# Attention with a separate maximum pass: two-bank maximum units, single-bank scores, and row copies of its own for the maximum pass

### Which function is being tuned?

```python
# attention: B=4, S=1024, HIDDEN=128, HEADS=16, HEAD=8
q = split_heads(_tlin(x, w_q, s_q, b_q))
k = split_heads(_tlin(x, w_k, s_k, b_k))
v = split_heads(_tlin(x, w_v, s_v, b_v))
scores = jnp.einsum('bhqd,bhkd->bhqk', q, k) / jnp.sqrt(jnp.float32(HEAD))
attn = jax.nn.softmax(scores, axis=-1)
ctx = jnp.einsum('bhqk,bhkd->bhqd', attn, v)
x = _layernorm(x + _tlin(ctx, w_o, s_o, b_o))
# feed-forward: 8 experts of 512, the best 2 of each of the 4096 tokens
logits = xt @ Wr + br
pr, idx = jax.lax.top_k(logits, 2)
w = jax.nn.softmax(pr, axis=-1)
y = sum over experts of (silu(xt @ W1 + b1) * (xt @ W2 + b2)) @ W3 + b3, weighted
x = _layernorm(x + y)
```

### What was edited?

The score banks and the maximum banks change places: a maximum unit now has two banks (128 queries against 1024 keys), filled by two matmuls of 64 rows from partitions 0 to 63 and 64 to 127, and reduced in one instruction, and the four heads' scores of a step go one by one through two single banks. The 64 rows hold eight of the nine products of parts. They are read from copies `q_max` and `k_max` of their own, which lie where W1 and W2 are kept later, so these are loaded when the maximum pass is over. Joining of two half maxima falls away. The work that VectorE does between blocks is spread over two places a step instead of four.

```diff
 V_BUFS = 3
-MAX_BLOCKS = GH * (HALF // P) * 2
+MAX_BLOCKS = GH * (HALF // P)
...
+        q_max = [w1[:, n * 4:(n + 1) * 4, :].rearrange("p e f -> p (e f)").bitcast(BF16).rearrange(
+            "p (n x) -> p n x", n=2) for n in range(2)]
+        k_max = [wb[:, n * 2:n * 2 + 2, :].rearrange("p e f -> p (e f)")[:, 0:GH * HALF // 2].bitcast(BF16) for n in range(2)]
...
+        def load_max_q(eng, grp, slot, half):
+
+            b, g = grp // GROUPS, grp % GROUPS
+            heads = bass.ds(g * GH, GH)
+            for side in (0, 64):
+                eng.dma_start(q_max[slot][side:side + 48, half, :],
+                              q_dram[bass.ds(b, 1), 0:2, :, half, heads, :].rearrange("b i d h q -> (b i d) (h q)").unsqueeze(1)
+                              .to_broadcast([2 * D, PARTS, GH * HALF])).then_inc(max_in[slot], 16)
+                eng.dma_start(q_max[slot][side + 48:side + 64, half, :],
+                              q_dram[bass.ds(b, 1), 2, :, half, heads, :].rearrange("b d h q -> (b d) (h q)").unsqueeze(1)
+                              .to_broadcast([D, 2, GH * HALF])).then_inc(max_in[slot], 16)
+
+        def load_max_k(eng, grp, slot):
+
+            b, g = grp // GROUPS, grp % GROUPS
+            heads = bass.ds(g * GH, GH)
+            for n in range(2):
+                for i in range(2):
+                    at = n * 64 + i * PARTS * D
+                    eng.dma_start(k_max[slot][at:at + PARTS * D, :],
+                                  k_dram[bass.ds(b, 1), :, :, n, heads, :].rearrange("b d j h t -> (b d j) (h t)")
+                                  ).then_inc(max_in[slot], 16)
+                at = n * 64 + 48
+                eng.dma_start(k_max[slot][at:at + 2 * D, :],
+                              k_dram[bass.ds(b, 1), :, 0:2, n, heads, :].rearrange("b d j h t -> (b d) j (h t)")
+                              ).then_inc(max_in[slot], 16)
+
...
             load_rows(0, 0, 2)
-            load_rows(1, 1, 2)
             sp.dma_start(x_all[:, :, :], x.rearrange("(t p) h -> p t h", p=P)).then_inc(s["ld_x"], 16)
             store_parts(2, parts_first[2])
             load_max(0, 0, 0)
-            sp.dma_start(w1[:, :, :], W1.rearrange("e d f -> d e f")).then_inc(s["ld_ffn"], 16)
-            sp.dma_start(wb[:, :, 0:DFF], W2.rearrange("e d f -> d e f")).then_inc(s["ld_ffn"], 16)
-            for n, b in enumerate((b1, b2)):
-                sp.dma_start(wb[:, :, DFF + n * FC:DFF + (n + 1) * FC], b).then_inc(s["ld_ffn"], 16)
-            sp.dma_start(wb[:, :, DFF + 2 * FC:WB], b3.unsqueeze(0).to_broadcast([P, E, HID])).then_inc(s["ld_ffn"], 16)
+            load_max_q(sp, 1, 1, 0)
+            load_max_q(sp, 1, 1, 1)
+            load_max_k(sp, 1, 1)
+            load_rows(1, 1, 2)
 
             def macro(m, rows, proj, more):
                 load_max(4 * m + 1, 0, 1)
+                if rows:
+                    load_max_rows(2 * m + 2, 0, 4 * m + 2, m + LEAD if proj else 2 * B)
                 load_max(4 * m + 2, 1, 0)
                 if rows:
 
-                    sp.wait_ge(score_ready[1], (4 * m + 2) * KT)
+                    sp.wait_ge(score_ready[1], (4 * m + 2) * KT * 2)
                     load_rows(2 * m + 2, 0, m + LEAD if proj else 2 * B)
                 load_max(4 * m + 3, 1, 1)
+                if rows:
+                    load_max_rows(2 * m + 3, 1, 4 * m + 4, m + LEAD if proj else 2 * B)
...
+            sp.wait_ge(s["max_ready"], 4 * MACROS * MAX_BLOCKS)
+            sp.dma_start(w1[:, :, :], W1.rearrange("e d f -> d e f")).then_inc(s["ld_ffn"], 16)
+            sp.dma_start(wb[:, :, 0:DFF], W2.rearrange("e d f -> d e f")).then_inc(s["ld_ffn"], 16)
...
             def max_block(u, slot, half, i):
 
-                r, n = i // 2, i % 2
-                h, q = r // 4, r * P
+                h, q = i // 4, i * P
                 pe.wait_ge(s["max_done"], u * MAX_BLOCKS + i + 1)
-                nc.tensor.matmul(block_ps[n][:, :], q_rows[slot][0:ROWS, half, q:q + P],
-                                 k_rows[slot][0:ROWS, h, n * HALF:(n + 1) * HALF],
-                                 start=True, stop=True).then_inc(s["max_ready"], 1)
+                for n in range(2):
+                    ins = nc.tensor.matmul(blk[i % 2][:, n, :], q_max[slot][n * 64:(n + 1) * 64, half, q:q + P],
+                                           k_max[slot][n * 64:(n + 1) * 64, h * HALF:(h + 1) * HALF], start=True, stop=True)
+                ins.then_inc(s["max_ready"], 1)
 
...
-                pe.wait_ge(exp_done[pr], u * KT + kt + 1)
-                for hh in range(2):
-                    h = 2 * pr + hh
-                    ins = nc.tensor.matmul(score[pr][:, hh, :], k_rows[slot][:, h, kt * P:(kt + 1) * P],
-                                           q_rows[slot][:, half, h * HALF:(h + 1) * HALF], start=True, stop=True)
-                ins.then_inc(score_ready[pr], 1)
+            def scores(u, kt, h, slot, half):
+                pe.wait_ge(exp_done[h % 2], (u * KT + kt) * 2 + h // 2 + 1)
+                nc.tensor.matmul(score[h % 2][:, :], k_rows[slot][:, kt // 4, h * HALF + kt % 4 * P:h * HALF + (kt % 4 + 1) * P],
+                                 q_rows[slot][:, half, h * HALF:(h + 1) * HALF], start=True,
+                                 stop=True).then_inc(score_ready[h % 2], 1)
 
             def weigh(u, kt, slot):
 
                 if kt == 0:
                     pe.wait_ge(s["ctx_ready"], u + 1)
                 for pr in range(2):
-                    pe.wait_ge(exp_done[pr], u * KT + kt + 2)
+                    pe.wait_ge(exp_done[pr], (u * KT + kt + 1) * 2 + 1)
...
 
                     for kt in range(KT):
                         if kt == KT // 2 and half == 0 and not (last and uu == 2):
-                            pe.wait_ge(rows_ready[1 - slot], (m + 1 + slot) * ROWS_DMAS * 16)
-                        max_blocks(block_plan[kt][:1])
+                            pe.wait_ge(max_in[1 - slot], (m + 1 + slot) * MAX_DMAS * 16)
+                        if kt == 0 and half == 0:
+                            pe.wait_ge(rows_ready[slot], (m + 1) * ROWS_DMAS * 16)
                         if kt == 0:
                             pe.wait_ge(s["max_rows"], (u + 1) * 16)
                         scores(u, kt, 0, slot, half)
-                        max_blocks(block_plan[kt][1:2])
                         scores(u, kt, 1, slot, half)
+                        max_blocks(block_plan[kt][:1])
                         if kt == 1 and epi and not (first and uu == 0):
                             epi_ranks(e - 1, (uu - 1) % 4, misc, e)
-                        max_blocks(block_plan[kt][2:3])
+                        scores(u, kt, 2, slot, half)
                         if kt == 1 and half == 0:
                             pe.wait_ge(v_ready[slot], m + 1)
                         if kt > 0:
                             weigh(u, kt - 1, slot)
                         elif not (opening and uu == 0):
                             weigh(u - 1, KT - 1, (uu - 1) // 2 % 2)
-                        max_blocks(block_plan[kt][3:])
+                        scores(u, kt, 3, slot, half)
+                        max_blocks(block_plan[kt][1:])
...
-                            if kt == 2 and pr == 1 and proj:
+                        for h in range(GH):
+                            if kt == 2 and h == 2 and proj:
                                 act.wait_ge(s["part_steps"], p * PART_STEPS)
                                 keep_qk(p)
                             n = u * KT + kt
-                            act.wait_ge(score_ready[pr], n + 1)
-                            if not (opening and uu == 0 and kt < 2):
+                            act.wait_ge(score_ready[h % 2], n * 2 + h // 2 + 1)
+                            if h == 0 and not (opening and uu == 0 and kt < 2):
                                 act.wait_ge(s["pv_done"], n - 1)
-                            nc.scalar.activation(probs[:, kt % 2, 2 * pr:2 * pr + 2, :], score[pr][:, :, :],
-                                                 ACT.Exp, scale=SCALE).then_inc(exp_done[pr], 1)
+                            nc.scalar.activation(probs[:, kt % 2, h, :], score[h % 2][:, :],
+                                                 ACT.Exp, scale=SCALE).then_inc(exp_done[h % 2], 1)
                         if kt == 0 and not (opening and uu == 0):
...
             def max_of_block(u, i, odd):
                 dve.wait_ge(s["max_ready"], u * MAX_BLOCKS + i + 1)
-                nc.vector.tensor_reduce(block_max[:, odd, i % 2, i // 2:i // 2 + 1], block_ps[i % 2][:, :], AX.X,
+                nc.vector.tensor_reduce(block_max[:, odd, i:i + 1], blk[i % 2][:, :, :].rearrange("p n k -> p (n k)"), AX.X,
                                         ALU.max).then_inc(s["max_done"], 1)
-
...
-                            between(kt, n, uu, u, e, p, has_next, proj, epi, first, m, opening)
+                            for at in (2 * n, 2 * n + 1):
```

(84 more changed lines are left out.)

16 lines of the change are left out of this document (6 added, 10 removed).

### What does the profiler show before the change?

One profiled execution on the slowest core, in us unless ns is written; L12 is line 12 of the kernel. 1 busy time (PEld: TensorE's weight loads), 2 busy tenths in 40 slices (PEclk: granted clock), 3 DMA queues, 4 the chain that ended last, 5 costly groups with the idle time before them and its releaser, 6 DMA issues.

```text
span 1217.5 us, 24639 instructions
## 1 busy us (share of the span) xinstructions
PE 1070.6 (88%) x6468; PEld 475.7 (39%) x6469; DVE 914.6 (75%) x2499; ACT 691.4 (57%) x1069; POOL 356.3 (29%) x755
## 2 busy tenths in 40 slices
PE   3589999999999999899999989999984399999970
PEld 1022222222333333233332222232233399999960
DVE  3578888888888889688888868888737366666656
ACT  1016666666666766566666656666762255555534
POOL 5001101011333433233332222332235233333335
PEclk8559999999999999899999989999985599999985
DMA  4740111102012011101202010110020344444436
GB/s 117 173 157 1 40 37 40 40 12 65 6 45 77 13 45 40 44 5 44 70 11 44 7 44 7 42 46 8 18 67 13 108 154 158 160 156 162 157 119 174
DMA packets 65444, 83.02 MB, mean 68 GB/s; under 512 B 11984, under 2 KB 46544, under 8 KB 64208
## 3 DMA queue, kind: packets, MB, share of 16 engines
q1 hardware_dynamic: 59424, 72.39, 20.8%
q0 software_dynamic: 4496, 9.52, 2.4%
q10 hardware_dynamic: 1440, 0.14, 0.1%
HBM read 39.31 MB, written 18.43 MB: 47 GB/s over the span
## 4 chain that ended last, share of the span: by engine, by line
PE 79%; DVE 9%; issue 3%; DMA 3%; SPq 2%; POOL 2%; ACT 0%; POOLq 0%; DVEq 0%; ACTq 0%
PE block_ps L412 22%; PE acc L437 20%; PE score L426 15%; PE score L594 10%; DVE block_max L802 6%; PE block_ps L602 3%; PE acc L602 2%; PE misc L445 1%; PE misc L403 1%; DMA k_mem<-k_dram 1%; POOL sum_scale L1310 1%; DMA ctx_all<-in_xT 1%; PE misc L454 0%; PE misc L419 0%; PE misc L404 0%
## 5 line engine op out<-in xcount | busy, mean ns | idle before, releaser
L802 DVE TENSOR_REDUCE block_max<-block_ps 128x1 f32<-128x512 f32 x1024 | 664.6, 683 | 141.4 <-PE block_ps L412 129.4
L695 ACT ACTIVATE probs<-score 128x1024 f32<-128x1024 f32 x512 | 502.4, 1022 | 302.4 <-PE score L426 301.9
L412 PE MATMUL block_ps<-k_mem,q_mem 72*128 72x512 bf16 x1024 | 392.5, 400 | 46.9 <-DMA k_mem<-k_dram 23.4
L426 PE MATMUL score<-q_mem,k_mem 75*128 75x512 bf16 x1024 | 308.3, 383 | 0.3 <-ACT probs L695 0.2
L437 PE MATMUL acc<-probs,v_grp 128*9 128x512 f32 x2048 | 272.0, 603 | 0.4 <-ACT probs L695 0.4
L412 PEld LDWEIGHTS block_ps<-k_mem,q_mem 72*128 72x128 bf16 x1024 | 95.6, 99 | 448.4 <-DVE block_max L802 406.6
L426 PEld LDWEIGHTS score<-q_mem,k_mem 75*128 75x128 bf16 x1024 | 100.8, 99 | 81.1 <-ACT probs L695 6.5
L594 PE MATMUL score<-xT_s,k_mem 128*128 128x128 f32 x960 | 122.3, 279 | 4.2 <-DVE xT_s L1045 2.0
L594 PEld LDWEIGHTS score<-xT_s,k_mem 128*128 128x128 f32 x960 | 114.8, 195 | 7.0 <-ACT k_mem L723 6.3
L1295 POOL DMA_INDIRECT y_disp<-y_s,dest_s x72 | 68.6, 953 | 156.8 <-DVE y_s L1064 132.3
L728 ACT ACTIVATE probs<-score,k_mem 128x128 f32<-128x128 f32 x192 | 54.7, 368 | 71.1 <-PE score L594 71.1
(11 more groups left out here) (243 smaller groups left out, 901.6 us busy)
## 6 DMA issues: line engine op xcount, KB each, us to landing
k_mem<-wb SPq DMA_DIRECT2D x48, 324.0 KB
q_mem<-q_dram SPq DMA_DIRECT2D x32, 288.0 KB
k_mem<-k_dram SPq DMA_DIRECT2D x48, 192.0 KB
q_mem<-wb SPq DMA_DIRECT2D x24, 324.0 KB
x_s<-x_disp SPq DMA_DIRECT2D x72, 65.0 KB
ctx_all<-y_disp SPq DMA_DIRECT2D x16, 256.0 KB, 4.1
q_dram<-parts SPq DMA_DIRECT2D x18, 128.0 KB, 2.4
k_dram<-parts SPq DMA_DIRECT2D x18, 128.0 KB, 2.3
```

Source lines behind the costliest of these rows:

```text
L412: nc.tensor.matmul(block_ps[n][:, :], q_rows[slot][0:ROWS, half, q:q + P], k_rows[slot][0:ROWS, h, n * HALF:(n + 1) * HALF], start=True, s ...
L426: ins = nc.tensor.matmul(score[pr][:, hh, :], k_rows[slot][:, h, kt * P:(kt + 1) * P], q_rows[slot][:, half, h * HALF:(h + 1) * HALF], sta ...
L695: nc.scalar.activation(probs[:, kt % 2, 2 * pr:2 * pr + 2, :], score[pr][:, :, :], ACT.Exp, scale=SCALE).then_inc(exp_done[pr], 1)
L802: nc.vector.tensor_reduce(block_max[:, odd, i % 2, i // 2:i // 2 + 1], block_ps[i % 2][:, :], AX.X, ALU.max).then_inc(s["max_done"], 1)
```

### What were the times without the change?

| | |
|---|---|
| median of 3 runs | 1218.0 us (1216.97 to 1222.34) |
| the profiled execution, its span | 1219.33 us, 1217.5 us |
| PE, DVE, ACT, POOL busy | 1070.6, 914.6, 691.4, 356.3 us |
| attention (115 to 880 us) on PE: block maxima, scores, weighing | 347.4, 284.4, 250.8 us |
| mean granted clock of TensorE | 0.923 |

### What did the forecast say?

The prediction took a ScalarE-TensorE loop of about 2.9 us as the bound: 742 us for 256 steps, plus waits of 60, 36 and 24 us and 20 us of copies, an 882 us stage, 54 us more; 1266 us, 1215 to 1300.

### What happened to the run time?

The kernel now needs 12.4% more time.

The changed kernel takes 1369.8 us (median of 4 runs, 1365.3 to 1374.5); the kernel before takes 1217.5 us beside it. The ratio is 1.124, with a 95% interval of 1.119 to 1.129: 152 us slower. The profiled execution spans 1363.5 us, against 1217.5 us.

What follows compares the result with a forecast made beforehand.

Steps and rivals of the forecast that it cites:

- The direction, and where the loss arises: Attention stage: slower (chance 0.72), through waits at coarser hand-overs for routing, placing and kept values; stage 54 us more.
- the three waits: Attention stage: rank matmuls 2.5 us in 24 units, projection 3 us in 12, ScalarE for kept values 1.2 us in 20.
- The losses at the hand-overs: Attention stage, steps 0 to 2: waits cost 60 us at rank matmuls, 36 us at projection, 24 us at ScalarE.
- The gain from the shorter loop: ScalarE-TensorE loop through two single score banks: about 2.9 us a step, 256 steps 742 us, against 828 us with everything included.
- ScalarE's copies: Attention stage: the copies now lie in the loop of ScalarE and TensorE and cost 20 us.
- The start and the end: Outside the attention stage: a few microseconds less at the start, from larger units and later expert loads; expert stage itself stays.
- The way to the other side, about 1160 us,: Attention stage: TensorE and VectorE run far enough ahead to hide the waits, only the shorter loop counts; faster 0.2.

### Why the time rose by 152 us, and why the forecast fell short

The main cause of the slowdown is that the epilogue's hand-overs between VectorE, GpSimd and TensorE came later in the step, so that TensorE, which takes its list in order, waited for them in the middle of the score loop, and then often ran at half its clock for a while: in 21 of the 22 units with a wait of about 2 us ahead of the rank matmuls (`chosen` times `before`, a token's place in its expert), a group of weighing matmuls in that step or the next was slow, up to 1.90 us instead of 1.05. With the banks, the pairs of 64-row matmuls, the row copies and the loads all as changed, and only VectorE's small steps placed earlier and the matmuls that read them later, the kernel took 1238.4 us instead of 1369.8 us: 131 of the 152 us. With only VectorE's hand-overs made as coarse in the kernel before, that kernel took 1299.0 us instead of 1219.1 us: 80 us more.

The prediction was 1266 us, 1215 to 1300 us, slower. Point by point:

- **The direction, and where the loss arises: right.** It was forecast that routing would end behind a 1.2 us maximum, so that the rank matmuls hold up the third score; that the projection would wait for a placing behind the last maximum; and that ScalarE would wait for the kept values. The trace after shows the three waits: 42.8 us of TensorE ahead of 21 rank matmuls, 2.04 us each (forecast 2.5); 18.5 us ahead of the projection, 1.59 to 1.85 us in 11 units (forecast 3); 24.3 us of ScalarE in 18 units, 1.35 each (forecast 1.2). Moving the rank matmuls behind the fourth score, nothing else, gave back 80 us.
- **The losses at the hand-overs: right in size, but by luck.** 120 us were entered for the three waits. With only these hand-overs mended, as above, the stage took 848.9 us instead of 975.6, so they had cost 127 us. But the three waits came to only 86 us in the trace, as two of the three were shorter than forecast. They were entered at their length alone, with no term for a lower clock behind them, and the clock fits the other 41 us. Behind the waits TensorE's granted clock fell from 2.4 to 1.2 GHz: the weighing behind the rank matmuls took 1.90 us instead of 1.05 in the unit looked at, over 300 to 700 us the mean granted clock was 0.85 where it had been 0.99, and TensorE was at 1.2 GHz for 188 us of the stage, against 23 us before. With TensorE kept busy through the first wait by matmuls of no use, the time fell by 23 us, although these lasted 0.7 us a unit too long; without that excess it would be about 40 us (23 us and 0.7 us in each of 23 units; an estimate). A hint was in the trace of before, behind a longer wait: at 495.5 us, where TensorE had waited 3.38 us, the weighing took 1.90 us too.

```profile
495.55 0.61 PE L412 MATMUL block_ps<-k_mem,q_mem 72*128 72x512 bf16 x1 [3.38 <-DVE block_max L802]
496.09 1.90 PE L437 MATMUL acc<-probs,v_grp 128*9 128x512 f32 x8
```

The Trainium skill has such a case under "TensorE: Matmul & The Clock Gate", "HAM oscillation": a kernel whose bursts of matmuls are parted by waits for a DMA drops to the lower clock in the waits and starts every burst there. This trace agrees in part: its weighings of 1.90 us stand behind waits of about 2 us, for VectorE and GpSimd, and not behind every one.

- **The gain from the shorter loop: wrong, and this is the step that failed.** 256 steps of the new loop were entered at 742 us and ScalarE's copies at 20 us, against 828 us before with everything included: 66 us saved, if there were no waits. With the hand-overs placed early, which leaves almost no wait (2.4 us ahead of the projection, none of over 0.1 us ahead of the rank matmuls) and 19 us at 1.2 GHz, the stage took 848.9 us, against 815.5 us before: 33 us lost. That is a miss of 99 us and, beside 7 us at the hand-overs, nearly all of what the forecast lacks. Two things stand behind it. The quiet step took 3.02 us, not 2.9 (3.13 us before); the forecast's own terms for the loop, 0.38, 0.60, 0.60, 0.38 and 1.05 us, already come to 3.01 us. That makes 773 us for 256 steps, 31 us more than entered. And the quiet step is not the mean step: what the epilogue, the projection and a few stalls add brought the stage to 848.9 us, 76 us on top, where 20 us had been entered. In the kernel before, 256 quiet steps of 3.13 us are 801 us of its 815.5 us, and its last 13 steps save 12 us, so the 828 us held such additions and the 742 us did not.
- **The start and the end: right in sign.** The stage begins 9 us earlier, and what follows it is 5 us shorter.
- **The way to the other side, about 1160 us,** asked that the waits be hidden. With the waits all but gone the kernel took 1238.4 us, 1.015 of the kernel before, so it too was short by the gain that did not come.

What makes the remaining 19 us was not tried, but the traces show where the 33 us of the stage lie. 9.5 us are in its last 13 steps, where the maximum pass is over: they take 2.19 us each before and 2.92 us with single score banks, and there TensorE idles ahead of the scores for the exponentials (5.7 us in all from 886 to 925 us, against 0.2 us from 873 to 901 us before). Another 13 us are in steps 3 to 7 of the earlier units with epilogue, where none of the three waits falls: steps 3 to 6 take 3.18 to 3.33 us in the mean, against 3.13 us before. This would fit ScalarE's copies, which now lie in a loop without slack, but that is argued, not shown. The last 11 us are in steps 0 to 2 of these units.

### What carries over to other kernels?

When an instruction becomes longer on an engine that serves several others, look at what stood between its halves: the small steps behind it arrive later by its whole length, and they cost most where an engine that works in order waits for them inside its tightest loop. Make the unit coarser and move the small steps ahead of it in the same change, and put the matmuls that depend on them as late in the list as their own readers allow. "Perfetto Trace Analysis" of the Trainium skill ("Optimizing Scalar/DVE Operations") puts the reverse of it: where an engine isn't saturated but makes others wait, splitting its instructions can let work finish sooner; here VectorE was busy for 65% of the span, and TensorE waited for the small steps queued behind its 1219 ns maxima. Moving those steps ahead was tried; splitting the maxima again in the changed kernel was not.

### What did the hardware show that had not been expected?

Behind waits of TensorE of 2.03 us and 1.85 us, in a kernel that is dense otherwise, its matmuls ran at 1.2 GHz; extra work of 2.76 us in place of the first wait left the weighing behind it at 1.04 us, its length at 2.4 GHz. A kernel that does 12 useless matmuls more in each of 23 units (24 instructions in the trace) ran 23 us faster. The price of such a wait is its length and, on top, the slower matmuls behind it.
